# Expert blocks sorted in grains of 32 rows, and one-hot tables shared by three engines, in an attention and mixture-of-experts kernel

### What does this kernel compute?

```python
# attention, h = 8 heads for each of 32 batches
qh = layernorm(x).reshape(256, 8, 256); kh = vh = ctx.reshape(256, 8, 256)
sm = softmax(einsum('bdm,bdn->bmn', qh, kh) / sqrt(8), axis=-1)
x = x + einsum('bmn,bcn->bcm', sm, vh).reshape(32, 64, 256)
# experts: EMB 256, MLP 512, 8 experts, top 2
xn = layernorm(x)
top_w, top_i = top_k(xn @ gate, 2); top_w = softmax(top_w)
h0, h1 = xn @ w0[e], xn @ w1[e]            # for the two experts e of each row
x = x + sum over the two of top_w * ((silu(h0) * h1) @ wo[e])
```

### Which lines change?

- `TAILS` is now (64, 32), so GRAIN is 32 and PER 4: NT = 34 steps, NMIX = 6 of them mixed, with four pieces in each. What is left of an expert is cut in a piece of 64 and one of 32 rows; the slot chain gets a second round of its three operations for tails (the `for a in range(len(TAILS))` loops). The loop over mixed groups has four rounds instead of two, and the plain steps are written out. The tables are as wide as before (NTL = 40).
- Three experts are staged for each mixed step instead of one. VectorE does its copies one step sooner: the w0 copy for piece n + 1 in step n - 1, the wo half in step n; the first of all in step 0.
- The first counting product stands behind pair 2 of the last tile, not pair 0.
- GpSimd's first root of the last tiles goes ahead of four wo loads.
- VectorE makes 16 of the 32 one-hots (tiles 0 and 1 of every four), ScalarE 8 (tile 2 of four, each by a Square into a buffer and a Relu), GpSimd 8 (tile 3 of four, by the same instruction as VectorE's). `slot_f` sets them off. The product waits for each by its own engine's count.
- ScalarE then does a Silu of one column that nothing reads.
- In the last step the two halves of the hidden product are parted by the output product of the step before, and VectorE scales that product's result ahead of its own multiplication.

```diff
-    TAILS = (64,)
+    TAILS = (64, 32)
...
-    ranks_at = {(T - 1, 0): 0, (T - 1, 7): 1}
+    ranks_at = {(T - 1, 2): 0, (T - 1, 7): 1}
...
+        by_act = [(k, t) for k in range(TOPK) for t in range(2, T, 4)]
+        by_pool = [(k, t) for k in range(TOPK) for t in range(3, T, 4)]
...
             load_each(load_w0, range(E))
-            load_each(load_wo, range(4, E))
...
             rsqrt_last(0, 2, 1)
+            load_each(load_wo, range(4, E))
...
+            g.wait_ge(places_done, 1)
+            for k, t in by_pool:
+                g.tensor_scalar(onehot_s[:, k, t, :], iota_s[:, :], slot_f[:, 0, k, t:t + 1], token1f[:, t:t + 1],
+                                ALU.is_equal, ALU.mult).then_inc(told_pool, 1)
...
+                a.wait_ge(places_done, 1)
+                for i, (k, t) in enumerate(by_act):
+                    a.activation(pt[:, i // 4, i % 4 // 2, i % 2 * P:i % 2 * P + P], iota_s[:, :], ACT.Square,
+                                 bias=slot_f[:, 0, k, t:t + 1], scale=-1.0).then_inc(apart, 1)
+                for i, (k, t) in enumerate(by_act):
+                    a.wait_ge(apart, i + 1)
+                    a.activation(onehot_s[:, k, t, :], pt[:, i // 4, i % 4 // 2, i % 2 * P:i % 2 * P + P], ACT.Relu,
+                                 bias=token1f[:, t:t + 1], scale=minus1f[:, t:t + 1]).then_inc(told_act, 1)
...
+            spread_onehots()
+            a.activation(mx[:, 0, 0, 0, 0:1], nbias[:, 2:3], ACT.Silu)
...
+            then(v.tensor_scalar(minus1f[:, :], token1[:, :], -1.0, None, ALU.mult))
...
-                onehots(k, range(T))
+                onehots(k, [t for t in range(T) if (k, t) not in by_act and (k, t) not in by_pool])
...
+                if sl.peeled and sl.t == 0:
+                    stage_w0(0, 0)
+                if n == EVERY - 1:
+                    if sl.c < AFTER - 1:
+                        stage_w0(sl.j + 1, 0)
+                    return
+                if n + 1 < PER - 1:
+                    stage_w0(sl.j, n + 1)
                 if n < PER - 1:
...
+                    e = expert_block(sl.j, n + 1)
+                    v.tensor_copy(wo_st[n][:, 0:FC // 2, :], wo_sb[:, bass.ds(e * FC, FC // 2), :]).then_inc(wo_copied[0], 1)
...
-                if sl.has(0):
...
+                if sl.has(0) and not (sl.peeled and sl.t == NT - 1):
+                    multiply(sl)
...
+                if sl.peeled and sl.t == NT - 1:
+                    multiply(sl)
...
+                if sl.peeled and sl.t == NT - 1:
+                    hidden(sl, e, (0,))
+                    output(sl.at(-1), e_before)
+                    hidden(sl, e, (1,))
+                    return
```

More of the change, by code:

```diff
@@ L206, in xattn_ffn_kernel @@
         token1f = sb("token1f", [P, T])
+        minus1f = sb("minus1f", [P, T])
+        by_act = [(k, t) for k in range(TOPK) for t in range(2, T, 4)]
+        by_pool = [(k, t) for k in range(TOPK) for t in range(3, T, 4)]
         total_i = sb("total_i", [P, E], i32)
@@ L338, in xattn_ffn_kernel @@
         told_done = sem("told_done")
+        told_act = sem("told_act")
+        told_pool = sem("told_pool")
+        places_done = sem("places_done")
+        apart = sem("apart")
         told_full = sem("told_full")
@@ L1196, in _ @@
             then(v.tensor_scalar(slot_i[:, 1], slot_i[:, 0], P - 1, None, ALU.bitwise_and))
-            then(v.tensor_copy(slot_f[:, 0], slot_i[:, 1]))
+            v.tensor_copy(slot_f[:, 0], slot_i[:, 1]).then_inc(places_done, 1)
+            v.wait_ge(places_done, 1)
             then(v.tensor_tensor(slot_f[:, 1], slot[:, :, :], slot_f[:, 0], ALU.subtract))
@@ L1251, in next_gather, with expert_block, stage_w0 @@
                 v.tensor_copy(gidx[sl.buf][:, :], tokg[:, bass.ds(sl.col, 1)]).then_inc(gidx_done, 1)
-            def expert_block(sl, c):
-                return v.value_load(expert_of[0:1, bass.ds(PER * sl.j + c, 1)])
+            def expert_block(j, c):
+                return v.value_load(expert_of[0:1, bass.ds(PER * j + c, 1)])
+            def stage_w0(j, n):
+                e = expert_block(j, n + 1)
+                for k in range(KC):
+                    v.tensor_copy(w0_st[n][:, k, :], w0_sb[:, bass.ds(e * KC + k, 1), :].rearrange("p o f -> p (o f)")
+                                  ).then_inc(w0_copied, 1)
             def stage(sl):
                 n = sl.c % EVERY
-                if n < PER - 1:
-                    e = expert_block(sl, n + 1)
-                    for k in range(KC):
-                        v.tensor_copy(w0_st[n][:, k, :], w0_sb[:, bass.ds(e * KC + k, 1), :].rearrange("p o f -> p (o f)")
-                                      ).then_inc(w0_copied, 1)
-                if 0 <= n - 1 < PER - 1:
-                    e = expert_block(sl, n)
-                    v.tensor_copy(wo_st[n - 1][:, 0:FC // 2, :], wo_sb[:, bass.ds(e * FC, FC // 2), :]).then_inc(wo_copied[0], 1)
+                if sl.peeled and sl.t == 0:
[6 more added lines that the diff above has]
+                    stage_w0(sl.j, n + 1)
+                if n < PER - 1:
+                    e = expert_block(sl.j, n + 1)
+                    v.tensor_copy(wo_st[n][:, 0:FC // 2, :], wo_sb[:, bass.ds(e * FC, FC // 2), :]).then_inc(wo_copied[0], 1)
             def turned_spares():
@@ L1286, in slot_rows, with multiply @@
                 then(v.scalar_tensor_tensor(row_of[:, :], tok[:, :], -1.0, empty[:, :], op0=ALU.add, op1=ALU.add))
+            def multiply(sl):
+                v.wait_ge(sil_done, sl.t + 1)
+                v.wait_ge(h1_full, sl.t + 1)
+                if sl.has(-2):
+                    v.wait_ge(inter_turned, sl.t - 1)
+                v.tensor_tensor(inter[sl.par], sil[sl.par], flat(max_ps[sl.par][:, 1]), ALU.mult).then_inc(inter_done, 1)
             def experts(sl):
@@ L1290, in experts @@
                     next_gather(sl.at(GX))
-                if sl.has(0):
-                    v.wait_ge(sil_done, sl.t + 1)
-                    v.wait_ge(h1_full, sl.t + 1)
-                    if sl.has(-2):
-                        v.wait_ge(inter_turned, sl.t - 1)
-                    v.tensor_tensor(inter[sl.par], sil[sl.par], flat(max_ps[sl.par][:, 1]), ALU.mult).then_inc(inter_done, 1)
+                if sl.has(0) and not (sl.peeled and sl.t == NT - 1):
+                    multiply(sl)
                 if sl.peeled and sl.t == 0:
@@ L1538, in _ @@
                     n = k * T + t
-                    pe.wait_ge(told_done, n + 1)
+                    if (k, t) in by_act:
+                        pe.wait_ge(told_act, by_act.index((k, t)) + 1)
+                    elif (k, t) in by_pool:
+                        pe.wait_ge(told_pool, by_pool.index((k, t)) + 1)
+                    else:
+                        pe.wait_ge(told_done, k * T // 2 + t // 4 * 2 + t % 4 + 1)
                     last = nc.tensor.matmul(pv_ps[:, 0, 0:NTL], lhsT=onehot_s[:, k, t, :], rhs=onehot_t[:, k, t, :],
@@ L1590, in weight, with hidden @@
                 return w[:, bass.ds(e * n + k, 1), :].rearrange("p o m -> p (o m)")
-            def hidden(sl, e):
+            def hidden(sl, e, halves=(0, 1)):
                 pe.wait_ge(xT_done, sl.t + 1)
@@ L1599, in hidden @@
                     pe.wait_ge(w1_copied, (sl.j + 1) * KC * (PER - 1))
-                for w, w_st, bank_of, full in ((w0_sb, w0_st, 0, h0_full), (w1_sb, w1_st, 1, h1_full)):
+                for bank_of in halves:
+                    w, w_st, full = ((w0_sb, w0_st, h0_full), (w1_sb, w1_st, h1_full))[bank_of]
                     if sl.mixed:
```

1 line of the change is left out of this document (added).

### What did one profiled run look like?

How to read it: one execution, slowest core, us unless ns; L and a number is a source line. 1 busy time by engine, 2 the same in 40 slices (tenths; PEclk the granted TensorE clock), 3 DMA queues, 4 the chain that set the end, 5 groups by cost and what they waited for, 6 DMA issues and landing times.

```text
span 497.7 us, 10117 instructions
## 1 busy us (share of the span) xinstructions
PE 438.9 (88%) x3288; PEld 225.4 (45%) x3289; DVE 285.8 (57%) x610; ACT 241.5 (49%) x476; POOL 212.1 (43%) x237
## 2 busy tenths in 40 slices
PE   4948998988999988979479999999999999999991
PEld 3412343433443433424234555555656666666650
DVE  7898989898869898866598423242322222222220
ACT  2654888878668879865202233333322222222220
POOL 9564040454554223296403244455463544444222
PEclk9875999999879999986776999999999999999997
DMA  8776569787967762449961022333333322233211
GB/s 242 218 217 168 139 197 221 220 228 212 262 177 200 199 173 87 126 119 393 398 236 42 22 42 43 53 46 50 53 47 50 63 43 42 42 49 50 30 21 21
DMA packets 42341, 65.27 MB, mean 131 GB/s; under 512 B 6330, under 2 KB 32251, under 8 KB 42299
## 3 DMA queue, kind: packets, MB, share of 16 engines
q1 hardware_dynamic: 28570, 38.49, 27.5%
q0 software_dynamic: 11424, 24.12, 20.8%
q10 hardware_dynamic: 2304, 2.10, 1.3%
HBM read 39.79 MB, written 24.58 MB: 129 GB/s over the span
## 4 chain that ended last, share of the span: by engine, by line
PE 52%; issue 19%; POOL 11%; DVE 7%; DMA 3%; ACT 2%; SPq 2%; ACTq 1%; POOLq 0%; DVEq 0%
PE max_ps L1611 22%; PE pv_ps L1633 6%; PE ring_ps L1633 5%; PE pv_ps L1484 3%; PE ring_ps L1570 3%; DVE mx L1001 3%; PE max_ps L1605 3%; PE ring_ps L1467 2%; POOL normed L636 2%; ACT pt L839 2%; PE ring_ps L1560 2%; POOL q_sb L622 2%; POOL num L616 2%; PE ring_ps L1628 2%; SPq L443 1%
## 5 line engine op out<-in xcount | busy, mean ns | idle before, releaser
L1001 DVE TENSOR_REDUCE mx<-max_ps 128x4 f32<-128x1024 f32 x128 | 150.2, 1216 | 19.2 <-PE max_ps L1343 19.1
L839 ACT ACTIVATE pt<-ring_ps 128x512 f32<-128x512 f32 x256 | 139.1, 598 | 32.4 <-PE ring_ps L1467 28.9
L1611 PE MATMUL max_ps<-w_sb,pt 128*128 x256 | 115.4, 593 | 1.0 <-ACT pt L903 0.9
L766 POOL DMA_INDIRECT out<-rb,sidx x36 | 56.8, 1578 | 96.8 <-DVE rb L1319 42.2
L1297 DVE TENSOR_TENSOR pt<-pt,max_ps 128x512 f32<-128x512 f32 x36 | 24.8, 688 | 104.9 <-issue 86.0
L1484 PE MATMUL pv_ps<-pt,w_sb 128*27 128x256 f32 (+2 forms) x1024 | 81.4, 402 | 1.1 <-ACT pt L839 0.5
L1611 PEld LDWEIGHTS max_ps<-w_sb,pt 128*128 128x128 f32 x256 | 46.1, 190 | 47.3 <-issue 47.3
L1467 PE MATMUL ring_ps<-Q,K 50*128 50x256 f16 x512 | 53.2, 288 | 11.6 <-ACT pt L839 8.9
L1343 PE MATMUL max_ps<-K,Q 48*128 48x256 bf16 x512 | 53.4, 289 | 11.0 <-DVE mx L1001 11.0
L910 ACT ACTIVATE pt<-ring_ps 128x512 f32<-128x512 f32 x36 | 21.5, 597 | 68.7 <-PE ring_ps L1570 68.7
L903 ACT ACTIVATE pt<-ring_ps 128x256 f32<-128x256 f32 x36 | 13.8, 384 | 67.1 <-PE ring_ps L1560 44.8
(11 more groups left out here) (216 smaller groups left out, 540.1 us busy)
## 6 DMA issues: line engine op xcount, KB each, us to landing
w_sb<-in_L_ffn_w_kernel POOLq DMA_DIRECT2D x16, 512.0 KB, 10.6
K<-k_img SPq DMA_DIRECT2D x14, 448.0 KB, 6.2
Q<-q_img SPq DMA_DIRECT2D x14, 448.0 KB, 7.7
k_img<-kpart SPq DMA_DIRECT2D x28, 192.0 KB, 3.7
q_img<-qpart SPq DMA_DIRECT2D x28, 192.0 KB, 3.4
wo_sb<-in_L_ffn_wo_kernel POOLq DMA_DIRECT2D x8, 512.0 KB, 12.7
acc<-pvs SPq DMA_DIRECT2D x6, 512.0 KB, 3.1
q_sb<-in_x SPq DMA_DIRECT2D x16, 128.0 KB, 4.1
```

The lines of the kernel that those rows point to most:

```text
L766: g.indirect_dma_start(xacc, bass.IndirectOffsetOnAxis(ap=sidx[sl.par][:, 0:1], axis=0), y_sb[sl.par], None, compute_op=ALU.add).then_inc( ...
L839: a.activation(pt[:, (2 * i + h) % PTN, :, :], bank(key)[:, :, :], ACT.Exp, scale=SCALE).then_inc(ring_read, 1)
L1001: v.tensor_reduce(mx[:, t % 2, :, :, p].rearrange("q mt h -> q h mt"), max_ps[n % 2][:, :, :, :], axis=AX.X, op=ALU.max).then_inc(max_read, 1)
L1611: last = nc.tensor.matmul(flat(max_ps[sl.par][:, bank_of]), lhsT=xT[sl.par][:, k * P:(k + 1) * P], rhs=weight(w, e, KC, k), start=(k == 0) ...
```

### How long did it take before?

| | |
|---|---|
| three runs | 504.45, 499.94, 501.8 us, median 501.8 |
| profiled execution | 499.44 us, span 497.7, mean granted clock 0.928 of 2.4 GHz |
| attention | 0 to 238.5 us, from about 219 its last tile |
| last tile's pairs and what prepares the experts | 219 to 270 us |
| 36 expert steps | 270.4 us to the end |
| DMA | 65.27 MB, mean 131 GB/s |

### What did the forecast say?

TensorE, 88% busy, was taken to bound the expert stage alone, with waits deciding ahead of it. The terms summed to -11.4 us: profiled 499.44 becomes 488.0, the median 501.8 becomes 490.4, range 484 to 495.

### What happened to the run time?

Faster: a run takes 3.1% less time than it did.

The changed kernel took 486.88 us (median of 4 runs, 486.16 to 489.81) beside 502.94 for the kernel before (4 runs): 0.969 of it, interval 0.963 to 0.976. Run again on another occasion it took 489.56 beside 502.81, ratio 0.972 (0.966 to 0.978). That is 13 to 16 us; 11.4 were forecast, 490.4 us with 484 to 495 around it. Some executions of a kernel are a few per cent slower than its others; the ratios and intervals here leave these out and are not quotients of the medians.

A forecast was written before the change was run, and what follows sets the result against it.

The forecast's parts named there:

- Steps: Expert stage: four plain steps go, two mixed ones come, -10.4 us; finer pieces in six mixed steps add +0.3.
- rival 3: Mixed steps: 32-column pieces run two at a time when streaming 512 columns, 31 us more, 521 us; chance 0.06.
- First step: First expert step: VectorE's additional copies and value loads delay TensorE's weight-slot products, +0.6 us (0 to 1.5).
- Copies: Mixed steps: staging three experts costs nothing in steady state; with the cover gone, 2 us.
- Rival 4: Mixed groups: copies or scatters hold them; 1 us waited in each of six gives 496 us; chance 0.07.
- Counting product and root: Ahead of the experts: TensorE's stall goes and the root comes sooner, -3.5 us (-2.4 to -4.6).
- Rival 2: Ahead of the experts: gain lost as TensorE stops later and the clock falls again, 3.5 more, 493.9 us; chance 0.12.
- One-hots: From `slot_f` to gather index: one VectorE operation let through per GpSimd one, +0.5 us (-3.6 to +5).
- Rival 1: One-hots stretch: the engines share the one-hots freely, 4.1 us less, 486.3 us; chance 0.18.
- Placement: Slot chain: a second tail size adds three 128x128 VectorE operations, +0.9 us with the small one for `minus1f`.
- Last step: End of kernel: earlier scatter goes sooner, but the last multiplication is no longer covered, +0.2 us (-0.8 to +0.9).
- the front: Stretch from the attention mark to the last order product, ahead of the experts: forecast -3.5 us.

The follow-up runs named there:

- e_ranks_back: Changed kernel with the first counting product back at pair 0 of the last tile: 21.08 us from attention mark to last order product, 17.08 in the change.
- e_root_back: Changed kernel with GpSimd's first root of the last tiles behind the four wo loads again: 21.78 us from attention mark to last order product, 17.08 in the change.
- e_no_act: Changed kernel with ScalarE's 8 one-hots given to VectorE (VectorE 24, GpSimd 8): 8.69 us from `slot_f` to gather index, 8.52 in the change.
- e_two_inputs: Changed kernel with eight additional GpSimd subtractions of two 128 x 128 tiles ahead of GpSimd's one-hots: gather index 2.5 us later than in the change.
- e_balanced: Changed kernel with 18 one-hots on VectorE, 9 on ScalarE, 5 on GpSimd: 6.98 us from `slot_f` to gather index, 8.52 in the change.
- e_root_early: Changed kernel with the root of the last tiles behind two w0 loads instead of eight: 15.65 us from attention mark to order product, 17.08 in the change.

### Why was the prediction right, and where its steps were wrong?

- **Steps: right.** 34 steps, mixed hidden products of 3.57 with 32 records; the price read off the order product's 32-column records held, and rival 3 is out. The term that I had too small is what a mixed step costs around its products: groups 24.11, 24.13 and three of 23.87 to 24.06, on average 0.17 over 23.88 where I had allowed 0.05 for each mixed step, and another 0.3 behind the sixth, some 1.2 us in all instead of 0.3. The pieces themselves cost nothing more (3.57 and 1.86); in four of the five groups the plain hidden product behind the mixed output product takes 3.64 to 3.69 instead of 3.44. Why is open. First step +0.58 (forecast +0.6): VectorE's copies run to 278.87, and TensorE's weight-slot products waited 1.28 us, not 0.70.
- **Copies: right in sum by luck, wrong in reason.** I wrote that they cost "nothing, in steady state" for their length, and priced a lost cover at 0.1 us steps, 2 us in all. What decides is not the length but the place in VectorE's order: with the old place each mixed step loses 2.1 us, two of them 1.7 more at half clock, and the step term turns from -8.7 to +7.05 (234.36 against 227.31). I costed the copies as an added load and did not see that their earlier place is what the gain in steps rests on. Rival 4 named copies or scatters and gave them 1 us in each group.
- **Counting product and root: right in size and in what meets at the second counting product, wrong in its lower end.** -3.96 against -3.5. But I gave the stall alone -2.4 as a lower gain, and the traces of e_ranks_back and e_root_back show 0 for either part alone. What failed is counting TensorE's stall as time of its own: the row turns start at whichever comes later, TensorE with its stall and slow clock or VectorE with the root, and with one of the two gone the other still sets the end. Rival 2, the clock falling at a later stop, came only in small: behind the wait of 0.75 to 0.97 us at the row turns the granted clock fell to 0.50 in four of the eight profiles that have both parts. In three of these it did so for 3.4 us, and the stretch takes 16.94 to 17.08, against 16.86 to 17.04 in the four where the clock stayed up; in e_no_act it did for 6.8 us, and the stretch takes 17.86.
- **One-hots: the wrong step.** I took +0.5 because in the earlier trace rows VectorE was let through once for each GpSimd operation, "the same kinds of instruction". VectorE's were the same kind; GpSimd's there was a two-input operation, here one tile and two pointer scalars. Beside two-input operations the rule held: in e_two_inputs VectorE's one-hots came one for each subtraction. Beside GpSimd's one-hots VectorE is hardly held (0.22 from one to the next as before; in a row of eight to twelve at most 0.15 is lost in all), and GpSimd is, by VectorE's two-input tables. Rival 1 was right about VectorE, wrong about the time: GpSimd's 8.10 us, inside my bounds of 5.5 and twice that, took the place of VectorE as the last. Hence -1.17, neither +0.5 nor -3.6.
- The Trainium skill, page "SBUF — State Buffer", section "SBUF: two separate sides", has it that whichever starts first, a GpSimd operation or a VectorE operation that uses both ports or has two SBUF inputs, keeps the ports for its whole length and the other blocks. The runs agree for VectorE's tables against the GpSimd operation that starts behind them (0.77 becomes 1.5), and for GpSimd's subtractions against VectorE's one-hots, which end just behind them. They do not agree for GpSimd's one-hots against VectorE's tables: in e_balanced the second table started at 258.99, 0.52 us into a one-hot, and took 0.81 as ever; in e_no_act it started at 257.02, 0.07 behind the start of one, took 0.81, and it was the GpSimd operation that took 1.55. Here the measurement decides.
- **Placement** +0.62 against +0.9, and this agrees by luck. By my own working it should have been 1.2 (3 x 0.33 is 0.99, and `minus1f` comes on top); `minus1f` ran in a gap at 211.57, ahead of the stretch, so the three operations cost 0.9. The 0.28 less in this profile is not theirs: the last normalisation (L1161) took 0.41 us here and in three others, 0.70 before and in the rest, the second profile of the change among them, and there the term is +0.90. **Last step** 0 against +0.2, in the profiles in which the clock held.

The sum was 11.4, the stretches give 13.5: 1.7 of the difference is the one-hots, 0.5 the front, 0.3 the placement, 0.4 the gather and the last step, and the steps take 0.8 of it back. The errors partly cancel; with the one-hots as measured the same sum gives 13.1.

### What carries over to other kernels?

A copy that another engine needs is costed by what stands ahead of it in its own engine's order, not by its length; ask when it can start. Two waits that end at the same point are not added: the later one counts, so undo one and see whether the other still sets the end, above all where the clock falls behind either. Before an interference is carried from one row to another, compare the inputs of both instructions, and when work is shared among engines, give each as many pieces as it can finish by the same time.

### What did the runs show of the hardware?

- A GpSimd `tensor_scalar` of 128 x 128 with one f16 tile took 0.77 us alone, 0.9 to 1.0 beside VectorE's instruction of the same kind and 1.5 beside a VectorE `tensor_tensor` of 0.83 us that started within 0.1 us of it; VectorE lost at most 0.15 us in a row of eight to twelve.
- Beside GpSimd subtractions of two tiles, one each 0.36 us, VectorE's one-hots came 0.36 us apart instead of 0.22, each 0.01 us behind the start of a subtraction (e_two_inputs).
- 32 products of 32 columns on four weights at once took 3.57 us where 16 of 64 columns took 3.58 and 8 of 128 took 3.44.
- TensorE's granted clock was 0.50 for 10.2 us from the end of a stop of 2.46 or 3.73 us on, and stayed at 1.00 in the same stretch in e_root_early, where the stops were taken away. Behind stops of 0.75 to 0.97 us it fell in four profiles of eight.
- The same attention code reached the same mark between 216.32 and 223.06 us in 14 profiles. Why is left open; no run was made for it.
